# A gated cross-attention and mixture-of-experts layer: the experts' down product in three products of rounded halves

**Profile.** The page is one execution under the profiler, slowest core; times in us unless marked ns, Lnnn a source line. Parts: engine busy times, 40 slices in busy tenths (PEclk is TensorE's granted clock), DMA queues, the critical chain, the costliest instruction groups (busy, mean ns, idle before and its releaser), DMA issues.

```text
span 589.4 us, 11866 instructions
## 1 busy us (share of the span) xinstructions
PE 553.0 (94%) x3212; PEld 442.4 (75%) x3213; DVE 355.5 (60%) x860; ACT 225.3 (38%) x760; POOL 337.7 (57%) x278
## 2 busy tenths in 40 slices
PE   5789999899887999988999999999999999999995
PEld 4456666666655888867888888888888888888884
DVE  6559767767764762224656665555566565445685
ACT  1687877777876321111222222211222222233231
POOL 5577899899876254671444855474454550236660
PEclk9799999999998999999999999999999999999999
DMA  7762010000020216234366877558557210112224
GB/s 259 284 227 80 29 28 19 27 27 18 28 80 21 90 64 222 90 118 166 111 206 205 286 275 262 190 189 295 190 178 262 82 52 19 36 57 87 86 76 143
DMA packets 32322, 76.07 MB, mean 129 GB/s; under 512 B 4897, under 2 KB 21409, under 8 KB 29345
## 3 DMA queue, kind: packets, MB, share of 16 engines
q1 hardware_dynamic: 12944, 51.52, 24.6%
q10 hardware_dynamic: 16272, 15.74, 8.4%
q0 software_dynamic: 3072, 8.39, 4.5%
HBM read 54.93 MB, written 18.61 MB: 125 GB/s over the span
## 4 chain that ended last, share of the span: by engine, by line
PE 83%; POOL 5%; DVE 5%; issue 4%; ACT 1%; DMA 1%; DVEq 0%; POOLq 0%; ACTq 0%
PE mid L673 14%; PE big L654 7%; PE big L656 7%; PE big L655 7%; PE big L573 5%; PE big L574 5%; PE big L575 5%; PE work L426 5%; PE big L455 4%; PE mid L664 3%; PE last L478 2%; PE work L441 2%; POOL arena L1346 2%; PE mid L466 2%; PE last L592 2%
## 5 line engine op out<-in xcount | busy, mean ns | idle before, releaser
L827 ACT ACTIVATE last<-arena 128x512 f32<-128x512 f32 x47 | 28.3, 602 | 184.0 <-DVE arena L1228 184.0
L757 ACT ACTIVATE arena<-big,nmax 128x128 f32<-128x128 f32 x256 | 90.7, 409 | 4.0 <-DVE nmax L943 4.0
L673 PE MATMUL mid<-dring,arena 128*128 x376 | 88.9, 379 | 0.0
L1228 DVE TENSOR_TENSOR arena<-big,bring 128x512 f32<-128x512 f32 x47 | 32.5, 691 | 87.0 <-PE big L656 87.0
L654 PE MATMUL big<-u_hi,xsT_hi 128*128 x188 | 82.4, 438 | 0.9 <-issue 0.9
L1346 POOL TENSOR_TENSOR arena<-arena,rinv 128x1024 f32<-128x1024 f32 x32 | 60.7, 1897 | 27.0 <-DVE rinv L951 27.0
L1362 POOL TENSOR_TENSOR u_lo<-arena,u_hi 128x2048 fp32r<-128x2048 f32 x16 | 73.3, 4584 | 1.3
L656 PE MATMUL big<-u_hi,xsT_lo 128*128 x188 | 73.7, 392 | 0.0
L673 PEld LDWEIGHTS mid<-dring,arena 128*128 128x128 f32 x376 | 67.8, 190 | 7.4
L655 PE MATMUL big<-u_lo,xsT_hi 128*128 x188 | 73.2, 389 | 0.0
L757 ACT ACTIVATION_READ_ACCUMULATOR arena<-big,nmax 128x1 f32 x256 | 63.8, 249 | 0.0
(11 more groups left out here) (162 smaller groups left out, 1158.4 us busy)
## 6 DMA issues: line engine op xcount, KB each, us to landing
arena<-up_w_dram SPq DMA_DIRECT2D x16, 1024.0 KB, 7.6
bring<-expert_bias_dram SPq DMA_DIRECT2D x16, 640.0 KB, 5.3
dring<-down_w_dram SPq DMA_DIRECT2D x18, 512.0 KB, 3.4
sorted_y<-arena ACTq DMA_DIRECT2D x47, 128.0 KB, 1.8
arena<-sorted_x ACTq DMA_DIRECT2D x43, 128.0 KB, 2.2
sorted_x<-dring SPq DMA_DIRECT2D x3, 1536.0 KB, 8.4
dring<-up_w_dram SPq DMA_DIRECT2D x2, 1024.0 KB, 4.8
xf_all<-xfs SPq DMA_DIRECT2D x16, 128.0 KB, 2.0
```

The source lines that it names most:

```text
L673: i = mm(mid[:, 1, 0:D], gT[:, p, c, :], dring[:, slot, c * D:(c + 1) * D], start=(c == 0), stop=(c == HC - 1))
L757: i = nc.scalar.activation(probs[:, u % 2, h, :], big[:, u % 2, h // 4, (h % 4) * CTX:(h % 4 + 1) * CTX], ACT.Exp, bias=nmax[:, u % 2, h:h ...
```

**Starting point.**

| what | value |
|---|---|
| time, median of 3 | 590.2 us (589.82 to 590.65) |
| the profiled execution's own time | 591.55 us |
| its span in the profile | 589.4 us |
| TensorE busy | 553.0 us (94%) |
| VectorE busy | 355.5 us (60%) |
| ScalarE busy | 225.3 us (38%) |
| GpSimd busy | 337.7 us (57%) |
| TensorE busy in 300 to 500 us | 200.0 us, granted clock 1.00 |
| VectorE's rounding copy of a block's rows (L1116, 128x256) | 414 ns mean |
| VectorE's bias add of a 128x512 bank (L1228) | 691 ns mean |
| chain that ended last | TensorE 83% of the span, GpSimd 5%, VectorE 5% |

**Computes.**

```python
x = x + tanh(g_xattn) * attention(layernorm(x), ctx)        # 16 sequences of 128 rows, 256 wide, 16 heads
xf = layernorm(x).reshape(2048, 256)
logits = xf @ Wg                                            # 16 experts
_, topi = top_k(logits, 2)
gates = softmax(where(mask, logits, -inf))
for e in range(16):
    h = silu(xf @ W1[e] + b1[e]) * (xf @ W11[e] + b11[e])   # 256 -> 512
    y = y + (h @ W2[e] + b2[e]) * gates[:, e, None]         # 512 -> 256: the down product
z = silu(xf @ Ws1 + bs1) * (xf @ Ws11 + bs11) @ Ws2 + bs2   # shared expert, 1024 hidden
out = x + tanh(g_ffn) * (y + z)
```

**Patch.** The down product is made of three matmuls per chunk, `hi*hi + hi*lo + lo*hi`, in fp32r. GpSimd splits an expert's down weights into `dx`, two slots deep, each time after it has split the up weights of the next expert; its loop over experts is unrolled. ScalarE's copy of the transposed hidden rows now rounds (`gT_hi`), and VectorE subtracts to get the rest (`gT_lo`). The rounding copy of the block's rows (`xsT_hi`) goes from VectorE to ScalarE. To make room, buffers are shared: `hb1` with `sil`, the product `gg` is written over `hb11`, `xs` lies over `xfs` and `xfT`, `oh`, `run` and the output bias of attention lie in `bring`, and the second half of the gathered rows lies in `raw`.

```diff
+        gT_hi = sb("gT_hi", [P, 2, HC, P], F32R)
+        gT_lo = sb("gT_lo", [P, 2, HC, P], F32R)
+        dx = sb("dx", [P, DSLOTS, HC, 2 * D], F32R)          # DSLOTS = 2
...
+        rows = sb("rows", [P, XBUFS * D])
+        xs = rows[:, :].rearrange("p (s n) -> p s n", s=XBUFS)
...
@@ SyncE
             sp.wait_ge(scattered, 16 * TILES * TOPK)
+            sp.wait_ge(xfT_kept, PAIRS)
...
@@ TensorE
             def down(b, p):
-                slot = pe.snap(item_of(b) % WSLOTS)
+                item = item_of(b)
+                slot = pe.snap(item % DSLOTS)
+                pe.wait_ge(down_split, item)
                 pe.wait_ge(gT_ready, b + 1)
                 if not (isinstance(b, int) and b < 1):
                     pe.wait_ge(y_ready, b)
                 for c in range(HC):
-                    i = mm(mid[:, 1, 0:D], gT[:, p, c, :], dring[:, slot, c * D:(c + 1) * D], start=(c == 0), stop=(c == HC - 1))
+                    mm(mid[:, 1, 0:D], gT_hi[:, p, c, :], dx[:, slot, c, 0:D], start=(c == 0), stop=False)
+                    mm(mid[:, 1, 0:D], gT_hi[:, p, c, :], dx[:, slot, c, D:2 * D], start=False, stop=False)
+                    i = mm(mid[:, 1, 0:D], gT_lo[:, p, c, :], dx[:, slot, c, 0:D], start=False, stop=(c == HC - 1))
                 i.then_inc(down_ps, 1)
...
@@ ScalarE
-                nc.scalar.activation(gT[:, p, :, :].rearrange("p c n -> p (c n)"), mid[:, 0, :], ACT.Copy).then_inc(gT_ready, 1)
+                nc.scalar.activation(gT_hi[:, p, :, :].rearrange("p c n -> p (c n)"), mid[:, 0, :], ACT.Copy).then_inc(gT_hi_ready, 1)
+
+            def round_rows(b, p):
+                act.wait_ge(xs_ps, b + 1)
+                if not (isinstance(b, int) and b < 2):
+                    act.wait_ge(up_ps, b - 1)
+                nc.scalar.activation(xsT_hi[:, p, :], work[:, 0:D], ACT.Copy).then_inc(rows_hi, 1)
...
@@ VectorE
             def copy_rows(b, p):
-                dve.wait_ge(xs_ps, b + 1)
                 if not (isinstance(b, int) and b < 2):
                     dve.wait_ge(up_ps, b - 1)
-                v.tensor_copy(xsT_hi[:, p, :], work[:, 0:D]).then_inc(rows_hi, 1)
                 dve.wait_ge(rows_hi, b + 1)
...
+            def round_rest(b, p):
+                dve.wait_ge(gT_hi_ready, b + 1)
+                if not (isinstance(b, int) and b < 2):
+                    dve.wait_ge(down_ps, b - 1)
+                v.tensor_tensor(gT_lo[:, p, :, :].rearrange("p c n -> p (c n)"), mid[:, 0, :],
+                                gT_hi[:, p, :, :].rearrange("p c n -> p (c n)"), ALU.subtract).then_inc(gT_ready, 1)
...
                 add_out_bias(n - 1, 1 - p)
+                round_rest(n, p)
...
@@ GpSimd
+            def split_down(i, slot, ring):
+                src = dring[:, ring, :].rearrange("p (c n) -> p c n", c=HC)
+                g.tensor_copy(dx[:, slot, :, 0:D], src).then_inc(down_hi, 1)
+                pool.wait_ge(down_hi, i)
+                g.tensor_tensor(dx[:, slot, :, D:2 * D], src, dx[:, slot, :, 0:D], ALU.subtract).then_inc(down_split, 1)
+
+            pool.wait_ge(w_odd, 32)
+            split_down(1, 1, 1)
+
             pool.wait_ge(raw_even, 16)
             pool.wait_ge(sh_ps, HC * TILES // GROUP)
             pool.wait_ge(split_done, 2)
             split(PIECES, raw[:, 0, :], 0, 0, 1)
+            pool.wait_ge(w_even, 64)
+            split_down(2, 0, 2)
...
+            def split_next_down(i, slot, ring):
+                end = pool.value_load(blk_end[0:1, bass.ds(i - DSLOTS - 1, 1)], min_val=1, max_val=BLOCKS)
+                pool.wait_ge(down_ps, end)
+                g.tensor_tensor(down_mark[:, :], mhalf[:, :], mhalf[:, :], ALU.mult)
+                pool.wait_ge(w_odd if slot else w_even, 16 * i + (16 if slot else 32))
+                g.tensor_tensor(pool_mark[:, :], mhalf[:, :], mhalf[:, :], ALU.mult)
+                split_down(i, slot, ring)
+
-            with pool.Fori(0, (E - 2) // 2) as i:
-                split_expert(2 * i + 3, 1)
-                split_expert(2 * i + 4, 0)
-            split_expert(ITEMS - 1, 1)
+            split_expert(3, 1)
+            for i in range(3, E + 1):
+                split_expert(i + 1, (i + 1) % USLOTS)
+                split_next_down(i, i % DSLOTS, i % WSLOTS)
```

More of the change, by code:

```diff
@@ L61 @@
 WSLOTS = 3
+DSLOTS = 2
 UCOLS = 2 * DC * HID
@@ L132, in flamingo_layer @@
         cnt = sb("cnt", [P, 2, E])
-        oh = sb("oh", [P, PAD + TILES, E])
-        run = sb("run", [P, 2, PAD + TILES, E])
+        MARKS = (PAD + TILES) * E
+        oh = bring[:, 1, 0:MARKS].rearrange("p (t e) -> p t e", e=E)
+        run = bring[:, 1, MARKS:3 * MARKS].rearrange("p (i t e) -> p i t e", i=2, e=E)
         pre = sb("pre", [P, 2, E // 2 + E])
@@ L142, in flamingo_layer @@
         blk_end = sb("blk_end", [P, E], I32)
-        ARENA = 16128
+        ARENA = 11264
         arena = sb("arena", [P, ARENA])
@@ L165, in flamingo_layer @@
         outT = part(UNITS * P).rearrange("p (u q) -> p u q", u=UNITS)
-        bo_bc = part(D)
-        bo_g = part(D)
+        bo_bc, bo_g = bring[:, 0, 0:D], bring[:, 0, D:2 * D]
         taken[0] = 0
         gshT = part(2 * HC * 512).rearrange("p (s c n) -> p s c n", s=2, c=HC)
-        sil = part(2 * 512).rearrange("p (s n) -> p s n", s=2)
-        rt = part(4 * TILES * E).rearrange("p (i n) -> p i n", i=4)
+        hb1 = part(2 * HID).rearrange("p (s n) -> p s n", s=2)
+        sil = hb1
+        rt = part(3 * TILES * E).rearrange("p (i n) -> p i n", i=3)
         blk_cmp = part(BLOCKS * E).rearrange("p (b e) -> p b e", e=E)
-        taken[0] -= (4 * TILES + BLOCKS) * E
-        blocks_at = taken[0]
-        hb1 = part(2 * HID).rearrange("p (s n) -> p s n", s=2)
+        blocks_end = taken[0]
+        taken[0] -= (3 * TILES + BLOCKS) * E
         hb11 = part(2 * HID).rearrange("p (s n) -> p s n", s=2)
-        gg = part(2 * HID).rearrange("p (s n) -> p s n", s=2)
-        gT = part(2 * HID).rearrange("p (s c n) -> p s c n", s=2, c=HC)
-        xs = part(XBUFS * D).rearrange("p (s n) -> p s n", s=XBUFS)
         ysb = part(2 * D).rearrange("p (s n) -> p s n", s=2)
+        assert taken[0] >= blocks_end
         raw = part(2 * UCOLS).rearrange("p (s n) -> p s n", s=2)
@@ L190, in flamingo_layer @@
         yg_a = xf_all[:, :, :].rearrange("p (t k) n -> p t k n", k=TOPK)
-        yg_b = arena[:, blocks_at:blocks_at + GATHERS * TOPK * D].rearrange("p (t k n) -> p t k n", t=GATHERS, k=TOPK)
-        xfs = sb("xfs", [P, 2, D])
-        xfT = sb("xfT", [P, DC, 2 * P])
+        yg_b = raw.rearrange("p s n -> p (s n)").rearrange("p (t k n) -> p t k n", t=GATHERS, k=TOPK)
+        rows = sb("rows", [P, XBUFS * D])
+        xfs = rows[:, 0:2 * D].rearrange("p (b n) -> p b n", b=2)
+        xfT = rows[:, 2 * D:].rearrange("p (c n) -> p c n", c=DC)
+        xs = rows[:, :].rearrange("p (s n) -> p s n", s=XBUFS)
         wg_pad = sb("wg_pad", [P, DC, P])
@@ L206, in flamingo_layer @@
         pool_mark = sb("pool_mark", [P, 1])
+        down_mark = sb("down_mark", [P, 1])
         head_mask = sb("head_mask", [P, RH])
@@ L213, in flamingo_layer @@
         gT_ready = sem("gT_ready")
+        gT_hi_ready = sem("gT_hi_ready")
+        down_hi = sem("down_hi")
+        down_split = sem("down_split")
         kT_ready = sem("kT_ready")
@@ L663, in transpose_hidden @@
                 for c in range(HC):
-                    i = tr(mid[:, 0, c * P:(c + 1) * P], gg[:, p, c * P:(c + 1) * P], ident)
+                    i = tr(mid[:, 0, c * P:(c + 1) * P], hb11[:, p, c * P:(c + 1) * P], ident)
                 i.then_inc(gt_ps, 1)
             def down(b, p):
-                slot = pe.snap(item_of(b) % WSLOTS)
+                item = item_of(b)
+                slot = pe.snap(item % DSLOTS)
+                pe.wait_ge(down_split, item)
                 pe.wait_ge(gT_ready, b + 1)
@@ L841, in store_rows, with slot @@
                 act.dma_start(sorted_y[bass.ds(b * P, P), :], ysb[:, p, :]).then_inc(y_st_odd if p else y_st_even, 16)
-            def slot(n, q, rows, store, ahead):
+            def slot(n, q, rows, store, ahead, behind=True):
                 if rows:
                     load_rows(n + AHEAD, (q + AHEAD) % XBUFS)
+                if behind:
+                    round_rows(n + 3, 1 - q % 2)
                 if ahead:
@@ L853, in _ @@
             load_rows(4, 0)
+            round_rows(0, 0)
             load_rows(5, 1)
+            round_rows(1, 1)
             silu(0, 0)
             load_rows(6, 2)
+            round_rows(2, 0)
             silu(1, 1)
+            round_rows(3, 1)
             copy_hidden(0, 0)
@@ L864, in _ @@
             for n in range(LOOPED + 1, BLOCKS):
-                slot(n, n % XBUFS, n + AHEAD < BLOCKS, True, n + 1 < BLOCKS)
+                slot(n, n % XBUFS, n + AHEAD < BLOCKS, True, n + 1 < BLOCKS, n + 3 < BLOCKS)
             def round_hidden(n):
@@ L1227, in add_biases @@
                     dve.wait_ge(g_ready, b - 1)
+                    dve.wait_ge(gt_ps, b - 1)
```

(9 more changed lines are left out.)

**After the run.** The kernel now needs 0.95% more time.

| | before | changed |
|---|---|---|
| time, median of 4 | 590.01 us (589.50 to 590.65) | 597.23 us (594.43 to 597.89) |
| ratio to before, 95% interval | | 1.0095 (1.0059 to 1.0130) |
| the profiled execution's own time, and its span | 591.55, 589.4 us | 597.48, 595.7 us |
| TensorE busy in the profile | 553.0 us | 546.6 us |
| GpSimd busy | 337.7 us | 395.9 us |

The ratio and its interval are the recorded estimate; the two medians by themselves are 1.2% apart. By either the kernel is slower.

The account below looks back on a forecast made before the run. TensorE was taken to bound the expert stage; about 9 us saved over 47 blocks, less a little for the hand-over from float32 transposes to rounded matmuls, gave 582.0 us, range 578.5 to 588.0 us.

Parts of the forecast that it names:

- The saving on TensorE: Expert stage, down product: 1.62 us in float32 becomes 1.43 us as twelve rounded matmuls, 0.19 us a block, about 9 us over 47.
- The loss that was feared: On TensorE, the hand-over from float32 transposes to rounded matmuls may cost some of the 0.19 us a block.
- VectorE ... gains some 0.3 us in a 5.1 us block and stays off the path.: VectorE loses the 0.41 us rounding copy and takes a subtraction of about 0.69 us, without delaying the kernel.
- All of it on the path: The TensorE gain of 0.19 us a block, about 9 us over 47 blocks, shortens the kernel in full.
- The strongest way to the other side: In two-block experts GpSimd falls behind; TensorE waits 14 us against 9 gained: 595 us; slower by over 0.2% given 0.12.
- the new work just fills that hole: GpSimd's extra split, about 3.2 us per expert, fits its 3.35 us idle before each split every 10.15 us at two-block experts.
- Seven waits of 2 us: TensorE would wait about 2 us for GpSimd at each of seven short experts, 14 us, if GpSimd fell behind.

**Why the prediction was wrong: a release that comes late, into a program that became longer.**

Forecast was 582.0 us (578.5 to 588.0), faster; measured are 597.23 us, against 590.01 us before.

**The saving on TensorE: right in sign, too small, and not where it was expected.** The prediction took 0.19 us a block, 1.62 us for the float32 down product against 1.43 us for twelve rounded matmuls, both read at the weight loads, and took some of it off for the hand-over from float32. With VectorE's subtraction left out and TensorE's program unchanged, blocks came every 4.84 us against 5.14 us before: 0.30 us saved. From start to start of the matmuls about 0.20 us of this lie in the up product (2.95 to 2.75 us), 0.09 us in the transposes (0.66 to 0.57 us) and 0.02 us in the down product itself (1.54 to 1.52 us). The part in the up product is the hand-over: its first two matmuls started 0.42 us apart behind a float32 down product and 0.23 us apart behind a rounded one. The loss that was feared is there and small: the first two rounded down matmuls behind the float32 transposes start 0.20 us apart, the others 0.12 us. Read at the weight loads, more of the same 0.30 us falls to the down product.

**The failed step: "VectorE ... gains some 0.3 us in a 5.1 us block and stays off the path."** Its busy time was estimated well, and it was the wrong measure. The change puts the subtraction last in VectorE's slot and lets it publish `gT_ready`, for which TensorE's sequencer stands still ahead of the next hidden transposes and the down product. That closes a loop over two blocks: 3.43 us from the up product's start to VectorE's first bias add, 3.50 us through VectorE's six operations, and 3.49 us in which the sequencer issues the 39 instructions up to the up product after next. The sum is 10.42 us, while TensorE's own work for two blocks is 9.67 us. So TensorE waited for issue before every second up product, about 0.5 us by the matmuls' rows (18 times, 9.4 us in 200 us) and 0.7 us by the weight loads' (19 times, 13.3 us). **This loop is the main cause:** with the same operations, but the subtraction and ScalarE's copy moved ahead in their engines' order, two blocks took 9.88 us and the kernel 583.43 us, 0.9877 of the time before (0.9826 to 0.9928), instead of 1.0095.

**Most of the loss needs both legs.** With the down product reading a fixed slot, which takes eight address instructions out of TensorE's program, and VectorE as changed, the kernel took 579.12 us, 0.9809 of before. With the release as late, but the old float32 down product, it took 593.19 us, 1.0020 of before (0.9987 to 1.0053). The late release is not free even so: the waits begin there (2.9 us by the weight loads in 200 us), two blocks took 10.36 us instead of 10.27, and executions at the same granted clock were some 2 us longer. With the longer program they took 10.46 us instead of the 9.67 us of TensorE's own work. The prediction counted the time of the matmuls and not the instructions that the sequencer has to issue between the release and the up product: 27 before, 39 after, four of the twelve more being address arithmetic. What it could have found in either program are the two fetches of a table entry, 1.4 us of the 3.49.

**"All of it on the path": not so.** That TensorE was busy for 200.0 of 200 us in the kernel before said nothing of how far ahead its sequencer was. It reached each up product 1.0 to 1.5 us before the engine did, and the change spent that.

**The strongest way to the other side, GpSimd falling behind at experts with two blocks, 595 us: near in time, wrong in cause.** GpSimd's round for an expert grew to 10.43 us, as estimated, but two blocks took 10.46 us, so it was hidden. With VectorE's subtraction moved ahead it showed: two slots of about 5.5 us in the stretch of two-block experts, where 4.84 us is usual. The prediction's step "the new work just fills that hole" measured the hole against blocks at the old pace, 10.15 us for two; at 9.67 us the round does not fit. Seven waits of 2 us, as priced, there were in no run.

**Not foreseen: the start of the expert stage.** The split of the first down weights moved GpSimd's split of the next expert's up weights 3.4 us later, onto VectorE's gate operations, one of which took 2.73 us instead of 0.16 us; the second up product came 11.92 us after the first instead of 10.13 us. With GpSimd held until these were done, the interval was 10.13 us again. That is 1.8 us of the 6.3 us.

**Open.** The interval between the third and the fourth up product grew from 5.03 to 6.83 us. TensorE stands idle three times in it, 1.27 us in all:

```profile
287.17 0.63 PE L673 MATMUL mid<-const,arena 128*128 128x128 f32 x4 [0.43 <-DVE gT_lo L1264]
288.11 0.38 PE L684 MATMUL mid<-dx,gT_hi 128*128 x1 [0.31 <-issue]
...
290.33 0.49 PE L663 MATMUL big<-u_hi,xsT_hi 128*128 x1 [0.53 <-issue]
```

The first wait ends with the new subtraction, and the fourth up product comes 3.30 us after it, so this looks like the same loop in the filling of the pipeline. But it is not all of it: without the subtraction the interval was 6.12 us, with the fixed slot 5.95 us, with the late release before the old down product 5.73 us, and with the subtraction moved ahead still 6.83 us. The 1.4 us before the first up product are not put down to the change: the kernel before with the late release has the same program up to there, and its first up product began at 268.92 us, 2.1 us later than in the kernel before. So executions differ there by more than that.

**What to carry to other kernels.**

An engine that is never idle can still be about to starve: look for how late each release reaches its sequencer and how many instructions it then has to issue before the engine runs dry, and add the legs up around the loop, over two blocks if the buffers are two deep. The sequencer's rows in the profile show how far ahead of its engine it is. Where a new operation publishes a semaphore that another engine's sequencer waits for, its place in its own engine's order matters more than its length. A change that makes the matmuls shorter and more numerous gives the sequencer more to issue in less time (here twelve instructions more for the same down product), so take address arithmetic and table fetches out of the loop with the same change; here the address arithmetic alone was enough, and the table fetches were not tried.

**What the runs showed of the hardware.**

- A VectorE operation on 128x16 elements took 0.16 to 0.17 us alone, 2.73 us while GpSimd subtracted 128x2048 elements (it ended at 272.26 us, GpSimd's at 272.22 us), and 4.25 us in the kernel with VectorE's subtraction moved ahead, again until GpSimd's had ended. VectorE's operations that read a PSUM bank, such as the bias adds of 0.69 us, kept their length beside the same GpSimd work. The Trainium skill's "GPSIMD Engine Reference", section "Key points", says that GpSimd shares its SBUF interfaces with VectorE and contends with VectorE instructions that have two SBUF inputs or run in a 2-port mode. The slowed operation has one SBUF tensor input, so by that page it would be the second kind; no run here shows its mode. The bias adds have one input in SBUF and one in PSUM, and the trace agrees in that they were not slowed.
- The first rounded matmul of an up product held TensorE 0.42 us when a float32 product stood before it, 0.23 us behind a rounded one, and 0.33 us behind a rounded one after a wait for issue (357.84 to 358.17 us in the changed kernel).
- The sequencer of TensorE took 3.49 us for 39 instructions of this mix (17 matmuls; the other 22 registers, addresses, waits and two loads of a table entry), and 3.9 us where a jump to the head of the loop lay between. Each of the two loads took 0.30 us, 0.7 us with the register instructions around it.
- The same kernel differs by the granted clock of its executions: in one series of thirteen the kernel before took 587.56 to 589.57 us at a mean granted clock of 0.994 or 0.995, and 591.32 to 593.81 us at 0.986 or 0.987. In its profile the clock was 0.66 between 20 and 30 us; in that of the kernel with the subtraction moved ahead, at a mean of 0.995, it was 1.00 there.
